# Eight row slots, joined row packets, later weights, and a new order of the same units

## What was changed

The ring of rows has eight slots in place of four; the first four lie in the memory of the first expert's weights. `state_rows` holds B and C of a state side by side, so that a row is read as one run of 2N numbers for each partition, and is written by two transfers in place of one. The weights of attention and MLP are asked for behind rows 8 to 14; B's rows go out behind row 15; the expert weights are asked for after all rows, those of expert 0 once 28 products with C are done. The four lists hold the same units in another order. On VectorE `neg` becomes a unit that may follow any number of `dt` units.

```diff
-NABAR, NRING, NBC, NGE = 3, 4, 4, 2
+NABAR, NRING, NBC, NGE = 3, 4, 8, 2
...
-BEHIND = {3: ("attn", ["place", "split"]), 5: ("attn", ["wqk"]), 7: ("attn", ["wv", "pick", "mb2"]), 9: ("attn", ["wo"]),
-          S + 1: ("mlp", ["mw1"]), S + 3: ("mlp", ["mw2"]), S + 4: ("mlp", ["gw", "eb2", "earlier"])}
+BEHIND = {8: ("attn", ["place", "split"]), 9: ("attn", ["wqk"]), 10: ("attn", ["wv", "pick", "mb2"]), 11: ("attn", ["wo"]),
+          12: ("mlp", ["mw1"]), 13: ("mlp", ["mw2"]), 14: ("mlp", ["gw", "eb2", "earlier"])}
...
     PE_: in_order(
-        "A.conv B.conv A.tr A.z*3 B.tr A.xp A.dt*3 B.z A.sum_s B.z A.sum_s B.z A.sum_s*2 B.xp A.sum_s*2 B.dt*2 "
-        "A.sum_s B.dt A.sum_s*9 A.wout*3 B.sum_s*2 A.tr B.sum_s A.gu*2 B.sum_s A.gu*2 B.sum_s A.dn*3 B.sum_s*3 "
+        "A.conv A.tr B.conv A.z*3 B.tr A.xp A.dt*3 B.z*3 A.sum_s*2 B.xp A.sum_s*3 B.dt A.sum_s B.dt*2 A.sum_s*10 "
+        "A.wout*3 A.tr B.sum_s*3 A.gu*2 B.sum_s A.gu*2 B.sum_s*3 A.dn*3 A.tr B.sum_s A.qp*3 A.v*2 A.qk*4 B.sum_s "
...
-        "A.e1 A.eo B.gate B.e1*2 A.eo B.e1*2 A.eo B.e1 A.eo B.e1 B.cbt B.e1 B.b2 B.e1 B.b2 B.e1 B.b2 B.e1 B.eo "
-        "B.e1 B.eo B.e1 B.eo B.e1*2 B.eo B.e1*2 B.eo B.e1 B.eo B.e1*5 B.eo B.e1 B.eo B.e1 B.eo*4"),
+        "B.m1*5 A.e1 B.m1 A.eo A.e1*2 B.m2*2 A.e1 B.m2 B.tr A.eo B.gate A.eo*2 B.e1*5 A.eo B.e1 A.eo B.cbt B.e1*4 "
+        "B.b2*3 B.eo*2 B.e1*2 B.eo B.e1*5 B.eo*3 B.e1*7 B.eo*6"),
...
     DVE_: in_order(
-        "A.conv A.norm A.scale B.conv B.norm A.z B.scale A.z*2 A.x1 B.x1 A.neg A.dt*2 A.dtend A.bx A.rec A.bx "
-        "A.rec A.bx B.z A.rec A.bx A.rec A.bx B.z A.rec A.bx A.rec B.z A.bx A.rec A.bx A.rec A.bx A.rec A.bx "
-        "A.rec A.bx A.rec A.bx A.rec A.bx A.rec A.bx B.dtend A.rec A.bx A.rec A.bx A.rec B.bx B.rec B.bx A.y "
+        "A.conv A.norm A.scale B.conv B.norm A.z B.scale A.z*2 A.dt A.neg A.dt A.dtend A.bx A.rec A.bx A.rec B.z "
+        "A.bx A.rec A.bx A.rec B.z A.bx B.z A.rec A.bx A.rec A.bx A.rec A.bx A.rec A.bx A.rec A.bx A.rec A.bx "
+        "A.rec A.bx A.rec A.bx A.rec B.dtend A.bx A.rec A.bx A.rec A.bx A.rec B.bx B.rec A.x1 B.bx A.y B.rec B.bx "
...
+        "B.x1 B.rec B.bx A.norm B.rec A.scale B.bx A.qp*3 B.rec B.bx B.rec B.bx B.rec B.bx A.S*5 A.pl B.rec B.bx "
...
-    state_rows = nc.dram_tensor("state_rows", (G, 2, S, N), F32, kind="Internal").ap()
+    state_rows = nc.dram_tensor("state_rows", (G, S, 2, N), F32, kind="Internal").ap()
...
-        bc = sb("bc", 128, NBC, 2 * N)
+        bc_own = sb("bc", 128, NBC // 2, 2 * N)
...
+        bc_ew = at(ew_at, "bc_early", 128, NBC // 2, 2 * N, dtype=F32)
+        assert NBC // 2 * 2 * N <= EW
+        bc = [bc_ew[:, k, :] for k in range(NBC // 2)] + [bc_own[:, k, :] for k in range(NBC // 2)]
...
             def rows_out(g):
                 sp.wait_ge(e_xpj.sem, e_xpj.at(g))
-                sp.dma_start(state_rows[g].rearrange("a s n -> (a s) n"), xd[g][R:R + 2 * S, :]).then_inc(s_rows.sem, 16)
+                for part in range(2):
+                    r = R + S * part
+                    sp.dma_start(state_rows[g, :, part, :], xd[g][r:r + S, :]).then_inc(s_rows.sem, 16)
...
-                    sp.dma_start(bc[:, j % NBC, :].rearrange("p (a n) -> p a n", a=2),
-                                 state_rows[g, :, j % S, :].partition_broadcast(128)).then_inc(s_bc[j % NBC].sem, 16)
+                    sp.dma_start(bc[j % NBC], state_rows[g, j % S].rearrange("a n -> (a n)").partition_broadcast(128)
+                                 ).then_inc(s_bc[j % NBC].sem, 16)
...
-                    elif j == S - NBC:
+                    elif j == S - 1:
                         rows_out(1)
-                    elif j in (S + 5, S + 8):
-                        first_layer((j - S - 5) // 3, (j - S - 5) // 3)
-                    elif j in (S + 7, S + 10):
-                        second_layer((j - S - 7) // 3, (j - S - 7) // 3)
+
+            first_layer(1, 1)
+            second_layer(1, 1)
+            sp.wait_ge(s_hc.sem, G * S - NBC // 2)
+            first_layer(0, 0)
+            second_layer(0, 0)
...
-                    dve.wait_ge(s_dtb[g].sem, 1)
+                    before = ORDER[DVE_][:ORDER[DVE_].index(item)]
+                    dve.wait_ge(s_dtb[g].sem, 1 + sum(u[:2] == ("dt", g) for u in before))
```

More of the change, by code:

```diff
@@ L153 @@
     PE_: in_order(
-        "A.conv B.conv A.tr A.z*3 B.tr A.xp A.dt*3 B.z A.sum_s B.z A.sum_s B.z A.sum_s*2 B.xp A.sum_s*2 B.dt*2 "
-        "A.sum_s B.dt A.sum_s*9 A.wout*3 B.sum_s*2 A.tr B.sum_s A.gu*2 B.sum_s A.gu*2 B.sum_s A.dn*3 B.sum_s*3 "
-        "A.tr B.sum_s A.qp A.v A.qp A.qk*2 A.v A.qk*3 A.qp A.qk*2 B.sum_s A.qk*3 B.sum_s A.qk*2 A.v A.S*2 B.sum_s "
-        "A.S B.sum_s A.S A.v B.sum_s A.mt A.S*2 B.sum_s A.pl A.S B.sum_s A.S2*2 A.S B.wout A.S2 A.mt B.wout A.S2 "
-        "A.pl A.ctx B.wout A.S2*4 A.sum A.ctx B.tr A.sum B.gu*4 A.ow*2 B.dn A.ow B.dn A.tr B.dn A.m1*5 B.tr A.m1 "
@@ L159 @@
-        "B.qp A.m2 B.qk A.m2 B.qk A.m2 B.qk B.qp B.qk B.qp B.qk*5 B.v B.qk*3 A.tr B.S*4 A.gate A.e1 B.S A.e1 B.v "
[5 rows of a table removed]
-    ACT_: in_order(
[L166 to L173, removed]
@@ L174 @@
-    DVE_: in_order(
-        "A.conv A.norm A.scale B.conv B.norm A.z B.scale A.z*2 A.x1 B.x1 A.neg A.dt*2 A.dtend A.bx A.rec A.bx "
-        "A.rec A.bx B.z A.rec A.bx A.rec A.bx B.z A.rec A.bx A.rec B.z A.bx A.rec A.bx A.rec A.bx A.rec A.bx "
-        "A.rec A.bx A.rec A.bx A.rec A.bx A.rec A.bx B.dtend A.rec A.bx A.rec A.bx A.rec B.bx B.rec B.bx A.y "
[L178 to L185, removed]
@@ new lines @@
+        "A.conv A.tr B.conv A.z*3 B.tr A.xp A.dt*3 B.z*3 A.sum_s*2 B.xp A.sum_s*3 B.dt A.sum_s B.dt*2 A.sum_s*10 "
+        "A.wout*3 A.tr B.sum_s*3 A.gu*2 B.sum_s A.gu*2 B.sum_s*3 A.dn*3 A.tr B.sum_s A.qp*3 A.v*2 A.qk*4 B.sum_s "
+        "A.qk*4 B.sum_s A.qk*4 A.v*2 A.S*2 B.sum_s A.S*2 A.mt B.sum_s A.S A.pl B.sum_s A.S2*3 B.sum_s A.S2 A.S "
+        "B.sum_s A.S*2 B.sum_s A.mt A.ctx A.pl B.wout*2 A.S2 B.wout A.S2*2 A.sum A.S2 B.tr A.ctx A.sum B.gu*4 "
[5 rows of a table added]
+    ACT_: in_order(
+        "A.tr A.z*3 B.tr A.xp A.dt*2 A.dtend A.dec*2 B.z A.dec*4 B.z*2 A.dec*2 B.xp B.dt B.acc*2 A.dec*2 B.dt "
+        "A.dec*4 B.dt B.acc B.dtend A.setup A.dec*2 B.dec*3 A.wout B.dec A.wout*2 B.dec A.scale1 B.dec A.tr B.dec "
+        "A.gu*2 B.dec A.gu*2 B.dec*4 A.dn*3 B.dec A.tr A.qp B.dec A.qp*2 A.v*2 A.qk*4 B.dec A.qk*8 A.v*2 A.mt "
+        "B.dec A.S2*4 A.mt A.ctx A.S2*4 A.ctx B.tr B.gu*4 A.w1*2 A.tr A.m1*4 B.tr A.m1*2 B.qp*3 B.qk*12 B.v A.tr "
+        "B.v*2 A.e1*2 B.mt A.e1*5 A.gate A.e1*5 B.v B.mt B.S2*4 A.w1 B.ctx B.S2*4 A.w1 A.e1*2 B.ctx A.e1 B.tr "
+        "A.e1*5 B.m1*6 A.e1*3 B.w2*2 A.e1 B.tr B.e1*5 B.gate B.e1*5 B.w1 B.e1*7 B.w1 B.w2 B.e1*7 B.w2"),
@@ new lines @@
+    DVE_: in_order(
+        "A.conv A.norm A.scale B.conv B.norm A.z B.scale A.z*2 A.dt A.neg A.dt A.dtend A.bx A.rec A.bx A.rec B.z "
+        "A.bx A.rec A.bx A.rec B.z A.bx B.z A.rec A.bx A.rec A.bx A.rec A.bx A.rec A.bx A.rec A.bx A.rec A.bx "
+        "A.rec A.bx A.rec A.bx A.rec B.dtend A.bx A.rec A.bx A.rec A.bx A.rec B.bx B.rec A.x1 B.bx A.y B.rec B.bx "
+        "B.rec A.norm B.bx B.rec B.bx B.rec B.bx B.rec A.gu B.bx A.gu B.rec B.bx A.gu B.rec B.bx A.gu B.rec B.bx "
+        "B.x1 B.rec B.bx A.norm B.rec A.scale B.bx A.qp*3 B.rec B.bx B.rec B.bx B.rec B.bx A.S*5 A.pl B.rec B.bx "
+        "B.rec A.S*3 B.y A.pl B.wout A.x3 B.wout*2 B.norm A.sum B.scale A.sum B.gu*3 A.ow B.gu A.ow*2 B.dn*3 "
[4 rows of a table added]
@@ L186 @@
     POOL_: in_order(
-        "A.norm B.norm A.acc A.hc*16 B.hc*2 A.norm B.hc*4 A.h0w B.hc*2 A.norm B.hc*8 B.norm B.h0w A.x5 B.norm "
-        "A.norm A.h1x B.x5 B.norm B.h1x")}
+        "A.norm B.norm A.acc A.hc*16 B.hc*2 A.norm B.hc*4 A.h0w B.hc*3 A.norm B.hc*7 B.h0w B.norm*2 A.x5 A.h1x "
+        "A.norm B.x5 B.norm B.h1x")}
 PLACES = place_banks()
@@ L340, in early_fusion_program @@
         s_h0 = [signal(f"tokens_in_{g}", 0) for g in range(G)]
-        s_rows = signal("state_rows_out", 16)
+        s_rows = signal("state_rows_out", 32)
         s_bc = [signal(f"bc_in_{r}", 0) for r in range(NBC)]
@@ L415, in b_or_c @@
         def b_or_c(j, part):
-            row = bc[:, j % NBC, part * N:part * N + N]
+            row = bc[j % NBC][:, part * N:part * N + N]
             return tok(row).unsqueeze(1).to_broadcast([128, MD, GB, L])
```

## What the kernel has to compute

```python
def selective_scan(z, W_xproj, W_dt, b_dt, A_log, D_skip):
    xdbl = jnp.einsum('bld,kd->blk', z, W_xproj)
    dt_in, Bm, Cm = jnp.split(xdbl, [DT_RANK, DT_RANK + D_STATE], axis=-1)   # 96, 16, 16
    dt = jax.nn.softplus(jnp.einsum('blr,dr->bld', dt_in, W_dt) + b_dt)
    A_bar = jnp.exp(dt[..., None] * -jnp.exp(A_log))
    Bx = (dt * z)[..., None] * Bm[:, :, None, :]
    _, h = jax.lax.associative_scan(comb, (A_bar, Bx), axis=1)     # h[l] = A_bar[l] * h[l-1] + Bx[l]
    return jnp.einsum('blds,bls->bld', h, Cm) + D_skip * z
# block 1
z = (h @ W_in.T) * sigmoid(h @ W_gate.T)
x = residual + selective_scan(z, ...) @ W_out.T
x = x + silu(hf @ W_gate_ffn.T) * (hf @ W_up.T) @ W_down.T
# block 2
x = x + attention(layernorm(x)) @ out_w.T + out_b
x = x + gelu(x @ mlp_w1 + mlp_b1) @ mlp_w2 + mlp_b2
for e in range(4):
    moe_out = moe_out + comb[..., e:e+1] * (gelu(xm @ exp_w1[e] + exp_b1[e]) @ exp_w2[e] + exp_b2[e])
```

## Baseline

| | before |
|---|---|
| median of 3 runs | 351.88 us (351.56 to 353.44) |
| span of the profiled execution, slowest core | 352.2 us (its own time is one of the three runs; the record does not say which) |
| TensorE, VectorE, ScalarE, GpSimd busy | 296.9, 225.6, 180.5, 83.3 us |
| granted TensorE clock, core 4 | 0.942 |
| chain that ended last | TensorE 58%, VectorE 18%, DMA 12% |
| DMA | 25.93 MB in 15,651 packets, 12,276 of them under 2 KB |
| a row of `bc`, from issue to landing | 6.2 us (median of 32) |

### One profiled run, no edit

How to read it: one execution, slowest core, us unless ns; L and a number is a source line. 1 busy time by engine, 2 the same in 40 slices (tenths; PEclk the granted TensorE clock), 3 DMA queues, 4 the chain that set the end, 5 groups by cost and what they waited for, 6 DMA issues and landing times.

```text
span 352.2 us, 4893 instructions; the slowest of 8 cores (344.5 to 352.2 us)
## 1 busy us (share of the span) xinstructions
PE 296.9 (84%) x1770; PEld 216.0 (61%) x1770; DVE 225.6 (64%) x394; ACT 180.5 (51%) x359; POOL 83.3 (24%) x71
## 2 busy tenths in 40 slices
PE   2694397573888996998869999699999999999997
PEld 2562263231355754544636777487877888879996
DVE  2545989799899768999666235585176005557572
ACT  1128456792635853832532253745782523776770
POOL 0170446463546626542020110200000102000000
PEclk9999589969698998999999999969999999999999
DMA  7924589866588984300000000002051000021331
GB/s 168 308 75 61 131 129 108 115 103 78 141 151 162 152 199 78 82 3 2 0 2 0 0 3 0 2 0 91 0 159 47 23 2 0 3 89 30 128 93 25
DMA packets 15651, 25.93 MB, mean 74 GB/s; under 512 B 1864, under 2 KB 12276, under 8 KB 15628
## 3 DMA queue, kind: packets, MB, share of 16 engines
q1 hardware_dynamic: 15416, 25.51, 34.3%
q10 hardware_dynamic: 212, 0.12, 0.2%
HBM read 25.12 MB, written 0.51 MB: 73 GB/s over the span
## 4 chain that ended last, share of the span: by engine, by line
PE 58%; DVE 18%; DMA 12%; issue 4%; ACT 3%; POOL 2%; SPq 1%; DVEq 0%; ACTq 0%; POOLq 0%
PE P L543 15%; DMA bc<-state_rows 10%; DVE ring L1198 8%; PE P L613 5%; DVE P L1189 5%; PE P L551 4%; PE P L552 4%; PE P L759 3%; DMA pT<-in_patches 2%; PE P L782 2%; PE P L783 2%; PE P L784 2%; POOL ring L1335 2%; PE P L760 2%; PE P L762 2%
## 5 line engine op out<-in xcount | busy, mean ns | idle before, releaser
L613 PE MATMUL P<-ring,ident 128*128 128x462 f32 (+1 forms) x128 | 61.9, 619 | 21.4 <-POOL ring L1335 21.3
L1335 POOL TENSOR_TENSOR ring<-ring,bc 128x846 f32<-128x846 f32 x32 | 58.6, 1831 | 68.1 <-DVE P L1189 65.9
L1198 DVE TENSOR_TENSOR_SCAN ring<-abar,P 128x852 f32<-128x852 f32 x32 | 61.7, 1927 | 2.0 <-issue 1.2
L613 PEld LDWEIGHTS P<-ring,ident 128*128 128x128 f32 x128 | 25.6, 216 | 46.2 <-POOL ring L1335 31.4
L792 ACT ACTIVATE abar<-dt,negA 128x282 f32<-128x282 f32 x96 | 43.1, 519 | 11.8 <-DVE ring L1198 11.7
L792 ACT ACTIVATE ge<-P,vec 128x282 f32<-128x282 f32 x48 | 23.5, 498 | 36.6 <-PE P L763 36.2
L1189 DVE TENSOR_TENSOR P<-zu,bc 128x846 f32<-128x846 f32 x32 | 33.5, 1047 | 9.1 <-DMA bc<-state_rows 6.8
L792 ACT ACT_TABLE_LOAD x19 | 24.4, 1283 | 8.1 <-DVE cxT L1267 4.6
L1310 POOL TENSOR_TENSOR sm<-sm,half 128x6 f32<-128x6 f32 (+1 forms) x8 | 9.5, 1188 | 71.4 <-DVE sm L997 32.0
L543 PE MATMUL P<-ew,ge 128*128 128x192 f32 (+1 forms) x144 | 25.5, 327 | 0.0
L543 PEld LDWEIGHTS P<-ew,ge 128*128 128x128 f32 (+1 forms) x144 | 20.4, 161 | 3.7 <-issue 1.2
(11 more groups left out here) (196 smaller groups left out, 629.6 us busy)
## 6 DMA issues: line engine op xcount, KB each, us to landing
bc<-state_rows SPq DMA_DIRECT2D x32, 282.0 KB, 6.2
ew<-in_ew SPq DMA_DIRECT2D x6, 768.0 KB, 5.8
ew<-in_ew SPq DMA_DIRECT2D x6, 576.0 KB, 5.3
w_mw<-in_mw SPq DMA_DIRECT2D x1, 768.0 KB
pT<-in_cw SPq DMA_DIRECT2D x2, 288.0 KB, 4.1
w_mw<-in_mw SPq DMA_DIRECT2D x1, 576.0 KB
w_wgf<-in_wgf SPq DMA_DIRECT2D x1, 512.0 KB, 7.0
w_wup<-in_wup SPq DMA_DIRECT2D x1, 512.0 KB, 7.9
```

What stands on the lines that cost most here:

```text
L613: last = mm(P[:, bank + i, 0:MD * GB * (cols.stop - cols.start)], ident[:, :], h[:, :, cols], start=(k == 0), stop=(k == S - 1))
L1198: T.tensor_tensor_scan(ring[:, j % NRING, :], abar[:, j % NABAR, :], bx_in_psum(), 0.0, ALU.mult, ALU.add).then_inc(s_h.sem, 1)
L1335: Q.tensor_tensor(v, v, b_or_c(j, 1), ALU.mult).then_inc(s_hc.sem, 1)
```

## Measured

Run time went up by 7.7%.

| | before | after |
|---|---|---|
| median of 5 runs | 351.88 us (350.14 to 354.04) | 380.11 us (379.2 to 391.31) |
| ratio | | 1.077, 95% interval 1.072 to 1.083 |
| span, slowest core of the profiled execution | 352.2 us | 377.4 us |
| TensorE busy / idle (span less busy) | 296.9 / 55.3 us | 302.8 / 74.6 us |
| granted TensorE clock of that core | 0.942 | 0.901 |

The change made the kernel 28 us slower.

The account below looks back on a forecast made before the run. VectorE sets the pace until about 158 us, TensorE from 160 us. Terms: 6.8 + 1 + 1 + 1 - 2 = 7.8 us, about 6.5 let through by TensorE's load: 351.9 - 6.5 = 345.4 us, range 339.5 to 351.5.

Parts of the forecast that it names:

- Rows waited for, 6.8 us gone: VectorE's products and scans, until about 158 us: the 6.8 us of waiting for rows should go almost whole.
- The first row lands 1 us sooner: At the start, on the path: the first row took 6.04 us to land; fewer, longer packets save 1 us.
- A's first transposition before B's convolution gains at most 1 us: TensorE's start: the transposition for A no longer stands behind B's convolution, gaining at most 1 us.
- Two small units on VectorE (`x1`, a scaling for each group) cost 2 us among the scans: A.x1 and B.x1 move from the start, where VectorE is free, to the scans: 2 us lost, half may hide.
- A's projection starts earlier, and all TensorE work behind it: After A's scans: time won there starts A's projection and all TensorE work behind it earlier; no separate size given.
- The units themselves stay the same, so the tail can shrink only by its gaps.: TensorE's tail: only gaps can shrink, a few us between 160 and 280 us; counted as 1 us gained.
- The way to the other side: Slower case, 0.08: queued later weights, and e1 runs of seven waiting for ScalarE, cost some 3 us net, 355 us.

## Afterwards

### Why the prediction was wrong

**What the time was.** Forecast 345.4 us and faster; measured 380.1 against 351.9 us. The main cause is the new order of units, and not the transfers: with the new lists alone the kernel took 8.5% longer than before (381.9 and 384.5 us), with the new transfers alone 1.2% less (349.0 against 352.9 us). In the new order TensorE, which runs its list in order, comes to units that hang on a round trip over the other engines with little or nothing in front of them that is ready: five waits for transpositions, 23.7 us, against 5.4 us before. On the slowest core idle TensorE rose from 55.3 to 74.6 us, and its busy time from 296.9 to 302.8 us for the same 1,770 matmuls, as the granted clock fell from 0.942 to 0.901. Moving just four transpositions of TensorE's list nearer to their producers, in the kernel with the old lists, cost 16.8 us (349.0 to 365.8). That shows the mechanism and that it is large enough for about half of the loss. It does not add up place by place: with six units put back in the changed kernel, the waits for transpositions fell by some 15 us and the time by only 5 to 8 us. Which places carry the rest, and whether ScalarE's and GpSimd's new lists have a share, stays open.

**Rows waited for, 6.8 us gone.** Right as a mechanism: idle time before the products fell from 9.1 to 2.6 us in the changed kernel, and to 4.9 us with the transfers alone. Too large as a gain: 6.8 us is what the slowest core waited, and the other seven waited 0 to 4.4 us. On the clock the slots, the joined rows and the late weights together were worth some 4 us.

**The first row lands 1 us sooner.** Mis-sized: 5.3 to 6.0 us before and 5.5 to 5.7 us behind the change on nine of ten cores whose chains show it (6.8 us on the tenth), so a few tenths of a microsecond at most.

**A's first transposition before B's convolution gains at most 1 us.** Wrong in sign. Before, the convolution of B (2.75 us of the chain) filled the time in which VectorE and GpSimd normalised A. After, TensorE waited 4.2 us idle, transposed, and then ran B's convolution in 4.2 us at a lowered clock, so that A's next projection started at 20.1 in place of 17.5 us. This is the same mistake on a small scale, and the new list showed it: nothing ready stands in front of that transposition any more.

**Two small units on VectorE (`x1`, a scaling for each group) cost 2 us among the scans.** The direction was right, but they took 0.9 us for A and 2.5 us for B, and B's stands two of B's units (a scan and a product) ahead of the statistics on which the 7.5 us wait hung.

**A's projection starts earlier, and all TensorE work behind it.** The first half was right: 95.3 us against 97.5 before as a median over the cores, and 95.2 with the new transfers alone. The second half failed with the new lists: A's third transposition started at 137.9 us against 133.0.

**"The units themselves stay the same, so the tail can shrink only by its gaps."** This is the step that failed, and the cause of the miss. The sum took the new order as something that could only close gaps, and gave it 1 us. An order can open them too, and did: five waits for transpositions, 23.7 us, against 5.4 us before. I had the two lists and did not go through what stands between each producer and the unit that hangs on it: three down projections were followed by three additions before the transposition, and by none after.

**The way to the other side** named runs of expert units waiting for ScalarE, and 3 us. Not seen: from 350 to 370 us, where such runs are, TensorE is busy 10.00 of each 10 us. A queue full of weights was not seen either: behind the patches at the start, TensorE's waits name no transfer. The price of a reordering that goes wrong was missing from the range.

### What to carry to other kernels

In an engine that runs its list in order, the first thing to read in a new order is what stands between a unit and the one that hangs on it through other engines, and whether that work is ready and as long as the round trip (4.5 us from the last projection matmul to the transposition here, 7.5 with two scans and a product of the other group on VectorE inside it). A wait of TensorE is not priced by its idle time alone: the work behind it may run at half clock, and in this kernel the second part can be nearly as large as the first (as a mean over the cores, 7.7 us more busy beside 9.5 us more idle for four misplaced units; 3.1 beside 24.1 us for all the new lists and transfers). When two changes come in one, run each alone first; a gain of 1.2% was hidden under a loss of 8.5%.

### What the runs showed that I had not expected

Putting units back one by one does not undo a bad order: six units moved back in TensorE's list gave back 5 to 8 us and made two new waits of 3.3 and 3.1 us, and a move on VectorE that let its own ready work go first started B's projection 3 us later. The new transfers, with the lists of before, cut the packets from 15,651 to 11,587 and the median time to landing of a row from 6.2 to 3.9 us on the slowest cores, yet the first row, asked for together with seven others, landed hardly sooner.

A single core can mislead: with the transfers alone the slowest core started A's projection at 98.7 us, later than the 98.0 us of the slowest core before, while the medians over the cores are 95.2 and 97.5 us.
